# The hand-over from attention to experts reordered, and one expert's w1 cast ahead in DRAM

### What is the reference?

```python
# x: [8, 2048, 1024]; c: [8, 1024]; H = 4 heads, 8 experts, top 2
mod = (silu(c) @ wmod).reshape(8, 6, 1, -1)
sa, ca, ga, sb, cb, gb = (mod[:, i] for i in range(6))
ga, gb = sign(ga) * max(|ga|, 0.25), sign(gb) * max(|gb|, 0.25)

h = layernorm(x) * (1 + ca) + sa
q, k, v = h @ Wq.T, h @ Wk.T, h @ Wv.T          # 1024, 1024, 2048 columns
g = log_sigmoid(h @ Wgk1.T @ Wgk2.T + bgk2) / 32
o = gated_linear_attention(q / 16, k, v, g)     # S_t = diag(exp(g_t)) S_{t-1} + k_t v_t^T; o_t = q_t^T S_t
o = o * rsqrt(mean(o * o) + 1e-5) * rms_w       # by head
x = x + ga * ((o * silu(h @ Wg.T)) @ Wout.T)

h = layernorm(x) * (1 + cb) + sb
top_v, top_i = top_k(softmax(h @ router_w.T), 2); top_v /= sum(top_v)
out = sum over e of gate[:, e] * (gelu(h @ w1[e]) @ w2[e])   # w1[e]: 1024 x 2048, w2[e]: 2048 x 1024
x = x + gb * out
```

### What was edited?

The heads of chunk 15 are computed right behind its scores, into four banks of PSUM instead of two in turn. The output product of chunk 14 follows, both halves, then the transposes of chunk 15 (the second half of them in a bank of their own) and its output product, from `v` in place of `ogT`. The second halves of the output products use a second temporary (`ez`) for the residual, and ScalarE evicts the transposed rows of chunk 14. Expert 7's w1 is cast in DRAM ahead of the other casts (80 casts in place of 72, at most nine per chunk, none in iteration 14) and loaded as bf16 by SP behind the fourth row gather. The float32 loads of w2 for expert 0 and 7 are issued at other places among the gathers.

```diff
+CASTS = [3, 9, 15, 21, 27, 33, 39, 46, 54, 62, 71, 80, 80]
...
+        HB = [OB[0], OB[1], SA, SB]
...
@@ sync
+                sp.wait_ge(t_g, 4 * NCH)
+                sp.wait_ge(d_pre[7], 16 * 8)
+                sp.wait_ge(d_row[3], 16)
+                for j in range(4):
+                    sp.dma_start(out=wg[:, j * 4096:(j + 1) * 4096].rearrange("p (c n) -> p c n", c=2),
+                                 in_=w17_d[j * 256:(j + 1) * 256, :].rearrange(
+                                     "(p c) n -> p c n", c=2)).then_inc(d_w7, 16)
@@ gpsimd
                 def precast(n0, n1):
-                    for n in range(n0, min(n1, 72)):
+                    for n in range(n0, n1):
+                        if n < 8:
+                            g.dma_start(out=w17_d[n * 128:(n + 1) * 128, :],
+                                        in_=w1_d[7168 + n * 128:7296 + n * 128, :]).then_inc(d_pre[7], 16)
+                            continue
+                        n -= 8
...
-                    precast(3 + (i - 3) * 6, 9 + (i - 3) * 6)
+                    precast(CASTS[i - 3], CASTS[i - 2])
...
                 scatter_rows(13)
-                first_w2(0, (2, 3))
                 scatter_rows(14)
+                first_w2(0, (2,))
                 scatter_rows(15)
...
                 gather_rows(2)
-                g.wait_ge(t_g, 64)
-                first_w1(1, (0,))
                 gather_rows(3)
                 gather_rows(4)
                 next_w1(0)
-                first_w1(1, (1,))
+                first_w2(0, (3,))
...
                     if s == 0:
-                        first_w1(1, (2,))
-                    elif s < 3:
-                        first_w2(1, (2 * s - 2,))
+                        g.wait_ge(t_out, 32)
+                        first_w2(1, (0,))
                     next_w2(s)
                     if s == 0:
-                        first_w1(1, (3,))
-                    elif s < 3:
-                        first_w2(1, (2 * s - 1,))
+                        first_w2(1, (1, 2))
+                    elif s == 1:
+                        first_w2(1, (3,))
@@ tensor
                 scores(R[2])
+                pe.wait_ge(v_U, 8 * (NCH - 1))
+                for h in range(NH):
+                    pe.wait_ge(v_og, 59 + min(h, 1))
+                    pe.wait_ge(a_Sb, 112 + 2 * h + 2)
+                    pe.wait_ge(v_am, 16)
+                    pe.wait_ge(a_v, 60 + h + 1)
+                    attend(HB[h], am, v, h, True)
                 pe.wait_ge(v_ogT, 30)
                 pe.wait_ge(v_lg, 14)
                 out_half(0, R[0])
-                head(15, 0)
-                head(15, 1)
-                pe.wait_ge(v_m, 29)
-                out_half(1, R[0])
-                head(15, 2)
-                head(15, 3)
                 pe.wait_ge(v_rk, 13)
                 rank(13, R[1], 0)
                 pe.wait_ge(v_og, 62)
                 transposes(T, sg, 8).then_inc(t_Tog, 1)
                 pe.wait_ge(v_og, 64)
+                transposes(Th2[0], sg, 8, 8).then_inc(t_Tog, 1)
+                out_half(1, R[2])
                 pe.wait_ge(v_ogT, 31)
-                transposes(T, sg, 8, 8).then_inc(t_Tog, 1)
+                pe.wait_ge(v_m, 29)
+                out_part(0, R[0], 0, 8, v)
                 pe.wait_ge(v_ogT, 32)
-                pe.wait_ge(v_m, 30)
-                out_half(0, R[0])
-                pe.wait_ge(v_U, 8 * (NCH - 1))
-                out_half(1, SB)
+                out_part(0, R[0], 8, 16, v).then_inc(t_out, 1)
+                out_part(1, SA, 0, 16, v).then_inc(t_out, 1)
...
@@ scalar
+                for u in range(2):
+                    for h in range(2 * u, 2 * u + 2):
+                        square(60 + h, HB[h], ssc[1][:, h:h + 1])
+                    head_roots(15, 2 * u, 2 * u + 2)
+                gate_exp(13)
                 rstd2(14)
-                gate_exp(13)
+                act.wait_ge(t_Th, 15)
+                act.wait_ge(t_rt, 14)
+                for k in range(8):
+                    mm = act.activation(out=h2T[:, k * 128:(k + 1) * 128], in_=T[:, k * 128:(k + 1) * 128],
+                                        func=AF.Identity, scale=modc[:, 32 + k:33 + k],
+                                        bias=modc[:, 24 + k:25 + k])
+                mm.then_inc(a_h2T, 1)
@@ vector
                 mask_scores(15)
-                add_out(14, 0, R[0])
-                residual(14, 0)
                 top2(13)
-                gated(15, 0)
-                gated(15, 1)
-                add_out(14, 1, R[0])
-                residual(14, 1)
-                gated(15, 2)
-                gated(15, 3)
+                for h in range(NH):
+                    gated_head(HB[h], sg, rsoc[1][:, h:h + 1], h, 32 + h // 2 + 1, 60 + h + 1)
                 evict_og(15, 0)
                 evict_og(15, 1)
+                row_gates(13)
+                add_out(14, 0, R[0])
+                add_out(14, 1, R[2], ez)
+                residual(14, 0)
+                residual(14, 1, ez)
                 stats2(14)
-                normalize2(14)
-                row_gates(13)
                 positions(13, R[1])
                 add_out(15, 0, R[0])
+                normalize2(14)
                 residual(15, 0)
-                evict_h2(14)
-                logits(14, R[2])
-                add_out(15, 1, SB)
-                residual(15, 1)
+                add_out(15, 1, SA, ez)
+                residual(15, 1, ez)
                 stats2(15)
+                logits(14, OB[0])
+                top2(14)
                 normalize2(15)
-                top2(14)
...
                 ve.wait_ge(v_tab, 1)
-                for s in range(4):
-                    ve.wait_ge(d_y[s], 64)
+                ve.wait_ge(d_y[0], 64)
                 slot_columns(0)
```

More of the change, by code:

```diff
@@ L86, in build_program @@
     w1b_d = nc.dram_tensor("w1b", [6144, 2048], BF16).ap()
+    w17_d = nc.dram_tensor("w17", [1024, 2048], BF16).ap()
     w2b_d = nc.dram_tensor("w2b", [3072, 2048], BF16).ap()
@@ L254, in build_program @@
         d_row = [sem("d_row%d" % j) for j in range(NRG)]
+        d_w7 = sem("d_w7")
         d_w1 = [[sem("d_w1%d%d" % (q, j)) for j in range(4)] for q in range(2)]
@@ L337, in build_program @@
         a_he = sem("a_he")
+        a_h2T = sem("a_h2T")
         a_self = sem("a_self")
@@ L423, in _, with first_w1 @@
                     wout_piece(j)
[L425 to L429, removed]
+                def first_w1():
+                    for j in range(4):
+                        r0 = j * 256
+                        g.dma_start(out=wqk[:, j * 4096:(j + 1) * 4096].rearrange("p (c n) -> p c n", c=2),
+                                    in_=w1_d[r0:r0 + 256, :].rearrange("(p c) n -> p c n", c=2)).then_inc(d_w1[0][j], 16)
                 def first_w2(q, js=range(4)):
@@ L478, in _ @@
                         gb_piece(i - 3)
-                    precast(3 + (i - 3) * 6, 9 + (i - 3) * 6)
+                    precast(CASTS[i - 3], CASTS[i - 2])
                     if i == 14:
                         g.wait_ge(t_k, 32)
-                        first_w1(0)
+                        first_w1()
                         g.wait_ge(t_v, 64)
@@ L689, in rank, with out_part @@
                     mm.then_inc(t_rk, 1)
-                def out_part(hf, bank, k0, k1):
+                def out_part(hf, bank, k0, k1, og=ogT):
                     for k in range(k0, k1):
                         w0 = hf * 8192 + k * 512
-                        mm = pe.matmul(bank, ogT[:, k * 128:(k + 1) * 128], wo[:, w0:w0 + 512],
+                        mm = pe.matmul(bank, og[:, k * 128:(k + 1) * 128], wo[:, w0:w0 + 512],
                                        start=(k == 0), stop=(k == 15))
@@ L1089, in _ @@
                 pe.wait_ge(v_og, 64)
+                transposes(Th2[0], sg, 8, 8).then_inc(t_Tog, 1)
+                out_half(1, R[2])
                 pe.wait_ge(v_ogT, 31)
-                transposes(T, sg, 8, 8).then_inc(t_Tog, 1)
+                pe.wait_ge(v_m, 29)
+                out_part(0, R[0], 0, 8, v)
                 pe.wait_ge(v_ogT, 32)
-                pe.wait_ge(v_m, 30)
-                out_half(0, R[0])
-                pe.wait_ge(v_U, 8 * (NCH - 1))
-                out_half(1, SB)
+                out_part(0, R[0], 8, 16, v).then_inc(t_out, 1)
+                out_part(1, SA, 0, 16, v).then_inc(t_out, 1)
                 pe.wait_ge(v_xn2, 15)
                 transposes(T, rowl[0], 8).then_inc(t_Th, 1)
-                pe.wait_ge(v_h2T, 15)
-                pe.wait_ge(v_am, 16)
-                route(R[2][:, 0:8])
+                pe.wait_ge(a_h2T, 1)
+                route(OB[0][:, 0:8])
                 pe.wait_ge(v_rk, 14)
@@ L1105, in _ @@
                 transposes(T, rowl[1], 8).then_inc(t_Th, 1)
[L1106 to L1110, removed]
+                pe.wait_ge(v_h2T, 15)
+                route(OB[1][:, 0:8])
+                rank(15, R[2], 0)
```

(65 more changed lines are left out.)

### What does the profiler show before the change?

The page is one execution under the profiler, slowest core; times in us unless marked ns, Lnnn a source line. Parts: engine busy times, 40 slices in busy tenths (PEclk is TensorE's granted clock), DMA queues, the critical chain, the costliest instruction groups (busy, mean ns, idle before and its releaser), DMA issues.

```text
span 1450.8 us, 23516 instructions; the slowest of 8 cores (1414.2 to 1450.8 us)
## 1 busy us (share of the span) xinstructions
PE 1258.2 (87%) x7554; PEld 615.6 (42%) x7554; DVE 670.7 (46%) x1744; ACT 436.3 (30%) x860; POOL 529.2 (36%) x566
## 2 busy tenths in 40 slices
PE   1677888499999999999972899999999998999996
PEld 1233433144444444444441444544443444444443
DVE  1334255366667766666656433323332333323331
ACT  1245332255555555455530111111111111111110
POOL 3000102022211112222202576666656665666651
PEclk9998898799999999999996899999998999999999
DMA  9996993748999998887698699528974886266222
GB/s 195 162 167 110 155 157 81 102 67 119 123 130 131 122 136 123 128 130 115 103 166 157 124 169 281 80 37 240 217 155 101 218 235 108 38 179 133 41 35 44
DMA packets 70518, 192.70 MB, mean 133 GB/s; under 512 B 41821, under 2 KB 42205, under 8 KB 59008
## 3 DMA queue, kind: packets, MB, share of 16 engines
q0 software_dynamic: 64640, 171.89, 68.9%
q1 hardware_dynamic: 5760, 19.31, 4.9%
HBM read 576.22 MB, written 76.09 MB: 450 GB/s over the span
## 4 chain that ended last, share of the span: by engine, by line
PE 72%; DMA 9%; DVE 9%; issue 6%; ACT 2%; POOL 1%; DVEq 1%; another core or an unknown queue 0%; ACTq 0%; POOLq 0%
PE R L1126 18%; PE R L624 16%; PE SB L1149 9%; PE SA L1149 9%; PE R L694 7%; PE T L588 4%; DMA mst<-wmod 4%; DMA xrows<-row,posi 3%; PE O L588 2%; DVE sg L1462 1%; DVE U L1452 1%; PE O L640 1%; DVE kd L1621 1%; DMA wo<-w2t 1%; DMA wv<-w2b,widx 1%
## 5 line engine op out<-in xcount | busy, mean ns | idle before, releaser
L1408 ACT ACTIVATE he<-R 128x512 bf16<-128x512 f32 x156 | 91.3, 597 | 549.1 <-PE R L1126 365.0
L467 POOL DMA_INDIRECT xrows<-row,posi x28 | 28.2, 1009 | 384.5 <-DVE posi L1603 341.2
L1126 PE MATMUL R<-wqk,hT 128*128 128x512 bf16 x672 | 161.7, 385 | 5.6 <-DVE hT L1477 3.3
L1126 PE MATMUL R<-wg,hT 128*128 128x512 bf16 x576 | 143.2, 390 | 6.1 <-issue 5.9
L1477 DVE TENSOR_SCALAR hT<-T,modc 128x128 bf16<-128x128 bf16 x424 | 111.5, 334 | 70.4 <-PE T L588 52.1
L1953 DVE SCALAR_TENSOR_TENSOR yb<-SA,gate,gbc 128x512 f32<-128x512 f32 x39 | 29.3, 750 | 232.8 <-PE SB L1149 147.4
L1149 PE MATMUL SA<-wv,heT 128*128 128x512 bf16 x336 | 127.6, 380 | 1.9 <-DVE heT L1946 1.5
L1149 PE MATMUL SB<-wv,heT 128*128 128x512 bf16 x336 | 127.4, 379 | 0.0
L624 PE MATMUL R<-wv,hT 128*128 128x512 bf16 x448 | 105.7, 384 | 21.9 <-DVE kd L1621 21.9
L694 PE MATMUL R<-wo,ogT 128*128 128x512 bf16 x496 | 117.1, 386 | 4.4 <-DVE ogT L1575 3.3
L1946 DVE COPY heT<-O 128x1024 bf16<-128x1024 bf16 x78 | 53.0, 689 | 136.6 <-remote 80.0
(11 more groups left out here) (313 smaller groups left out, 1954.6 us busy)
## 6 DMA issues: line engine op xcount, KB each, us to landing
w1b<-w1t POOLq DMA_DIRECT2D x48, 512.0 KB, 23.0
w2b<-w2m POOLq DMA_DIRECT2D x24, 512.0 KB, 15.4
xring<-x SPq DMA_DIRECT2D x18, 512.0 KB, 20.3
y<-xring SPq DMA_DIRECT2D x16, 512.0 KB, 7.6
mst<-wmod POOLq DMA_DIRECT2D x8, 768.0 KB, 13.4
mst<-wmod POOLq DMA_DIRECT2D x8, 512.0 KB, 26.0
wqk<-WqkT POOLq DMA_DIRECT2D x4, 1024.0 KB, 52.2
wv<-WvT POOLq DMA_DIRECT2D x4, 1024.0 KB, 76.2
```

The source lines that it names most:

```text
L1126: mm = pe.matmul(R[(4 * s + j) % 3], hT2[s % 2][:, k * 128:(k + 1) * 128], w1q[q][:, w0:w0 + 512], start=(k == 0), stop=(k == 7))
L1408: act.activation(out=he[s % 2][:, j * 512:(j + 1) * 512], in_=R[(4 * s + j) % 3], func=AF.Gelu).then_inc(a_he, 1)
```

### How fast was the old version?

| | |
|---|---|
| measured, median of 3 (lowest, highest) | 1469.64 us (1465.77, 1530.05) |
| span of the profiled execution, slowest core (fastest core) | 1450.8 us (1414.2) |
| PE / DVE / ACT / POOL busy | 87% / 46% / 30% / 36% |
| last product of the chunk loop ends, scores of chunk 15 start | 739.7, 740.53 us |
| half of an output product at the full clock (16 matmuls) | 3.62 us |
| last positions (`posi` of chunk 15) | 785.55 us |
| first transposes of slot 0 | 799.38 us |
| idle of PE ahead of the second product's `wo` for its DMA (`wo<-w2t`) | 2.6 us |
| precast issues (`w1b`, `w2b`), median to landing | 48 at 23.0 us, 24 at 15.4 us |

### What happened to the run time?

The kernel now needs 1.4% more time.

The changed kernel takes 1486.11 us (median of 4; the kernel before 1467.7 us, median of 4), where 1458 us was forecast. The ratio is 1.0137 with the interval 1.0093 to 1.0181: slower by some 20 us, clear of the interval and under 2%.

A forecast was written before the change was run, and what follows sets the result against it. Between the chunks' last projection and the first expert slot a dependence chain, no engine, was taken as the limit. Terms: 1469.6 - 10 - 2 + 2, about 1459 us; stated 1458 us, range 1446 to 1470.

The forecast's parts named there:

- The spare time there just about takes them, I estimate; I charge 2 us for late x loads and leftovers.: Chunk loop by chunk 13: spare DMA time at share 0.87 just about fits eight more casts; cost 2 us.
- The way to the other side: Chunk loop: 8 to 9 casts per chunk saturate DMA, x and w1 late, scatter queues; about 1482 us, no separate chance.
- The positions of chunk 15 come some 10 us earlier: Hand-over: 6 us from heads of chunk 15 going first, about 4 from ScalarE's eviction and the second residual.
- The gather follows: Hand-over: whether the first gather also comes earlier depends on the DMA queue; 7.05 us before it is scatter landing.
- Expert 7's weights: the 2 us: Expert slots: earlier w2 pieces give back about 2 us; SP's loads of expert 7's w1 should be hidden until slot 3.

### Why was the prediction wrong?

**Main cause.** The change casts 80 pieces of weights in DRAM instead of 72 and issues them by chunk 13, up to nine per chunk instead of six. They fill POOL's DMA queue. Row scatters are issued in the same queue and land behind them; VectorE may not overwrite one of two row buffers until the scatter of two chunks earlier has landed, and it stops there for 16.7 to 33.3 us a core. Everything in flight stops with it, and the clock falls to 0.80 in one stretch. The loop, which ends at the scores of chunk 15, ends 31.0 us later on average. The hand-over, from there to the first transposes of gathered rows, is 9.2 us shorter, the stretch from those to slot 3's second product 4.0 us longer, and the rest 2.0 us shorter. Three measurements show that the casts and the wait are the cause: with the casts alone put into the kernel before, the loop of four cores at the full clock ended at 762.9 us (737.2 before, 767.5 changed); with the casts as changed and a third row buffer, VectorE's waits were gone and it ended at 740.5 us; with the eight casts issued behind the hand-over it ended at 741.3 us and the first gathered transposes came at 793.9 us, ahead of the 798.0 before. In this last run TensorE waited 46.83 us for a weight gather issued behind the eight casts, and started 3.2 us after the last of them had landed (853.84 against 850.6). The Trainium skill, "DMA: Bandwidth & Descriptors", section "Queues, rings and completion order", says of the rings behind SP's and ACT's queues that each DMA engine consumes descriptors in ring order; on POOL's queue this trace agrees.

No run moved the casts or the scatters to another queue, so how much of a scatter's delay is its place in the queue and how much the shared, full engines isn't separated. The two profiles point to the place: casts into `w2b` in POOL's queue went from 15.4 to 35.8 us until landing, SP's loads of x from 20.3 to 25.9.

**The step that failed: "The spare time there just about takes them, I estimate; I charge 2 us for late x loads and leftovers."** The step took the DMA share of 0.87 ahead of the hand-over for room in which the casts may lie anywhere, and charged 2 us. They were 31.0 us in the loop. The share is a mean; what counts is what stands ahead of a scatter when it is issued. The trace of the kernel before has the numbers for it: on core 3, six casts issued from 672.5 us on landed from 679.8 to 701.4 us, 4.3 us apart, and the next scatter was issued at 705.64, behind nothing. From scatter to scatter a chunk took 39.9 us (705.64 - 665.78). In the changed kernel nine casts issued from 693.5 us on landed from 714.5 to 752.7 us, 4.8 us apart. By these spacings, as an estimate, eight or nine casts need 34 to 43 us of the queue, about a whole chunk, so the backlog stays; the scatters issued at 593.45, 644.56, 686.73 and 735.67 held VectorE until 621.31, 664.07, 711.78 and 755.18 us. No wait of VectorE for x is among the changed kernel's from 300 to 790 us; the dependence that cost the time, row buffer on landed scatter, was in the code and in no term of the sum.

**The way to the other side was named, with the wrong link.** The prediction's rival had eight or nine casts per chunk saturate the DMA engines and put that at 1482 us, near the measured 1486.11, but by late x loads and late first weights. The share did reach 1.00 to 1.05, so the start of that chain was right. It lay outside the stated range, which ended at 1470 us. That the time stayed within 2% of the kernel before, which was given 0.91, is no support for the working: a gain of 10 us was meant and a loss of some 20 came. The terms of the sum also give 1459.6 us, and not the 1458 that was stated.

**The positions of chunk 15 come some 10 us earlier: nearly right.** From the scores of chunk 15 to the last positions the cores took 45.3 us before and 36.1 after, 9.2 us less on average. The idle 4.35 and 1.65 us ahead of chunk 15's output product did go, and the product took 3.61 in place of 5.26 us. Core 3, the slowest, gained least, 7.7 us (785.55 - 740.53 before, 811.24 - 773.92 after). ScalarE's eviction took 2.92 us where VectorE's took 2.10, and TensorE still waited 3.21 us for it.

**The gather follows: only in part.** With 72 casts and everything else of the order changed, the positions came 9.7 us earlier after the scores, but the first gathered transposes only 5.7 us: POOL stood idle for 10.8 us between the last scatter and the first gather, against 6.8 before. Two reasons are possible and no run tells them apart: positions that come earlier meet the queue's backlog earlier, and the change moves a w2 piece between the last two scatters. With the same w2 order the changed kernel has 6.9 us there, which speaks for the backlog: its loop had stalled, and the queue could work off what it had. So its shorter hand-over, by 9.2 us, is in part owed to the stall, and is luck for that step.

**Expert 7's weights: the 2 us came, another wait came with them.** Before, TensorE waited 2.4 to 3.5 us on every core for expert 7's w2, behind the start of slot 3's second product. In the changed kernel no core does, and this last stretch is 2.0 us shorter on average, as forecast. Slot 3's first product with `wg` waits for no DMA either. But the stretch ahead of it, from the first gathered transposes to slot 3's second product, grew by 4.0 us on average. In it six cores now wait 1.0 to 3.5 us for slot 1's weight gather, which none did before; SP's loads and a w2 piece are in flight at that time, and which of them delays it wasn't tried. On cores 0 to 3 TensorE also sat idle in short gaps for which the trace names no releaser, and on core 3 eight matmuls behind them took 3.62 us against 1.89; why wasn't tried. With the w2 pieces moved and w1 still loaded from float32 in POOL's queue, this stretch took 85.6 us, so the earlier w2 pieces need w1 out of that queue.

### What carries over to other kernels?

Before adding bulk transfers to a queue, list the small transfers that stand in it and who waits for each; price the addition by the backlog ahead of them, not by the mean share of the engines. The trace has both terms: the spacing of landings, and the time from one small transfer to the next. A ring of buffers that is freed by a landed DMA turns a late DMA into a stopped engine, and a longer ring moves the debt only as far as the next wait for that queue: here 31 us in the loop became 18 us more at the hand-over (67.7 against 50.0 us). Spread evenly over the chunks, the 80 casts cost the loop 1.7 us and the hand-over took 67.0 us (59.2 before), and the kernel was no faster than before. If the bytes must be moved at all, the end to look for is a stage whose transfers nobody waits for, in pieces small enough for what stands behind them. And when a stage got shorter behind one that got longer, check how much of the gain is owed to the loss ahead of it.

### What did the runs show of the hardware?

Casts of 128 rows of 2048 from float32 to bf16 within DRAM, issued in a row, landed 4.3 us apart with six per chunk, 4.8 with nine, and 5.3 when eight stood together with weight loads behind the hand-over (core 3 each time). Six per chunk left the queue room; seven brought the DMA share to 0.97 to 1.01. And a wait of VectorE costs more than its own length: on cores 0 to 3 the loop grew by 1.8 to 7.4 us more than VectorE's waits for landed scatters, on core 3 by 33.4 us (773.92 - 740.53) with 26.1 us of waits, in stretches whose granted clock was 0.89 and 0.80 where it had been 1.00.
